# A two-layer fusion block: the first norm, linear attention, rotated keys, scores and router logits in a new order

### What does this kernel compute?

```python
h = concat([patches @ Wp + bp + pos, txt], axis=1)            # 8 x 192 x 64
z = layernorm(h)
alpha, beta, unary = z @ Wa.T, z @ Wb.T, z @ Wu.T + bu
scores = (alpha @ beta.T) * (1 - eye(N))                      # no softmax
h = h + (scores @ unary / N) @ W_r.T + z
z = layernorm(h)                                              # _L0_ffn_ref gets this
q, k, v = heads(rmsnorm(z) @ wq.T), heads(... wk.T), heads(... wv.T)
q, k = rope(q), rope(k)                                       # 4 query heads, 2 key heads of 16
x = z + softmax(causal(q @ k.T / 4)) @ v @ wo.T
flat = rmsnorm(x)
probs = softmax(flat @ router_w.T)                            # 8 experts, top 2, renormalised
h = h + x + sum_e weight_e * (silu(flat @ w1[e].T) * (flat @ w3[e].T)) @ w2[e].T
# layer 1: additive attention with tanh, then a mixture of experts with gelu, then a layer norm
```

### What does the change do?

The norm of a chunk is split into a subtraction of the mean and a scaling, and the scaling of a chunk is done an iteration later. The transposes, products and per-image sums of the linear attention follow chunk by chunk, and its second part runs in two halves of four images. The weight scaling (L565, L566) moves behind part of that. The second norm starts with the first half. Idle matmuls (`keep_busy`) stand at the head of the norm and between stages. Z's second scaling becomes one pass behind the second image's maxima. Scores start with the first keys, in swapped banks, and the nine idle matmuls before them are gone. The router logits follow by group.

```diff
+XB = (0, 1, 3, 3)
 # ScalarE
-            feature_major(TA, S["zT_mm"], S["zT"])
-            for q in range(PAIRS):
...
+            rows_in(0)
+            values_in(0)
+            rows_in(1)
+            values_in(1)
+            rows_in(2)
+            sums_in(0)
+            values_in(2)
+            rows_in(3)
+            products_in(0)
+            values_in(3)
+            sums_in(1)
+            products_in(1)
 # VectorE
-            norm(H, Z, "z1")
+            def centred(g):
+                t = slice(4 * g, 4 * g + 4)
+                return marked(V_.tensor_tensor(Z[:, t, :], H[:, t, :], bc(mv[:, t, 0], D), ALU.subtract))
+            def scaled(dst, factor, g):
+                t = slice(4 * g, 4 * g + 4)
+                return V_.tensor_tensor(dst[:, t, :], Z[:, t, :], bc(factor[:, t], D), ALU.mult)
+            for g in range(PAIRS + 1):
+                if g < PAIRS:
+                    seen(stats(H, g))
+                    seen(moments(g))
+                    variance(g)
+                    n_centred[g] = centred(g)
+                if g:
+                    seen(n_centred[g - 1])
+                    dve.wait_ge(S["rstd"], ROOT["z1"] + g)
+                    scaled(Z, rstd, g - 1).then_inc(S["z1"], 1)
...
+            weighted_values(0)
+            seen(weighted_values(1))
+            seen(diagonal(0))
+            own_values(0)
+            weighted_values(2)
             dve.wait_ge(S["ld_w64"], 16)
             V_.tensor_scalar(w64[0:D, q0:v1], w64[0:D, q0:v1], w("ln1")[0:D], None, ALU.mult)
             V_.tensor_scalar(w64[:, r0:w31], w64[:, r0:w31], w("ln2"), None, ALU.mult).then_inc(S["lnw_ready"], 1)
...
+            attended(0)
+            second_stats(0)
+            seen(weighted_values(3))
+            n_diagonal = diagonal(1)
+            queries_input(0)
+            seen(n_diagonal)
+            n_own = own_values(1)
+            second_stats(1)
+            seen(n_own)
+            attended(1)
+            queries_input(1)
+            second_stats(2)
+            second_stats(3)
+            queries_input(2)
+            queries_input(3)
             for g in range(PAIRS):
-                standard(H, Z, rstd, g).then_inc(S["z2"], 1)
                 dve.wait_ge(S["qk_mm"], g + 1)
...
             for b in range(B):
-                bk = 4 * (b % 2)
+                bk = 4 - 4 * (b % 2)
...
+                if b == 1:
+                    dve.wait_ge(S["rstd"], ROOT["z2"] + 1)
+                    V_.tensor_tensor(Z[:, :, :], Z[:, :, :], bc(rstd[:, :], D), ALU.mult).then_inc(S["z2"], 1)
 # TensorE
+            pe.wait_ge(S["gc_ready"], 1)
+            pe.wait_ge(S["ld_b"], 48)
+            keep_busy(9)
+            transposes(Z, S["z1"], S["zT_mm"], (0,))
+            keep_busy(2)
+            products(0)
+            transposes(Z, S["z1"], S["zT_mm"], (1,))
+            summed(0)
+            products(1)
+            transposes(Z, S["z1"], S["zT_mm"], (2,))
+            summed(1)
+            products(2)
+            transposes(Z, S["z1"], S["zT_mm"], (3,))
+            summed(2)
+            through_weights(0)
+            products(3)
+            others(0)
+            summed(3)
+            keep_busy(1, 0)
+            through_weights(1)
+            keep_busy(1, 0)
+            others(1)
+            keep_busy(4, 0)
...
             input_rows(0)
+            queries_keys_values(0)
             input_rows(1)
-            queries_keys_values(0)
+            keep_busy(2, 3)
+            queries_keys_values(1)
             input_rows(2)
-            queries_keys_values(1)
             input_rows(3)
             queries_keys_values(2)
             queries_keys_values(3)
...
-            keep_busy(9, 3)
-            pe.wait_ge(S["keys"], PAIRS)
             pe.wait_ge(S["vall"], 1)
-            for b in range(B):
+            pe.wait_ge(S["rope_cs"], PAIRS - 1)
+            scores(0)
+            pe.wait_ge(S["rope_cs"], PAIRS)
+            for b in range(1, B):
                 scores(b)
...
+            router_rows(0)
+            logits(0)
+            router_rows(1)
+            logits(1)
+            router_rows(2)
+            router_rows(3)
+            logits(2)
+            logits(3)
```

More of the change, by code:

```diff
@@ L353, in feature_major, with rows_in, values_in, sums_in @@
                     nc.scalar.copy(dst[0:D, g * CW:(g + 1) * CW], bank(g, D, CW)).then_inc(ready, 1)
-            feature_major(TA, S["zT_mm"], S["zT"])
-            for q in range(PAIRS):
+            def rows_in(q):
+                act.wait_ge(S["zT_mm"], q + 1)
+                nc.scalar.copy(TA[0:D, q * CW:(q + 1) * CW], bank(q, D, CW)).then_inc(S["zT"], 1)
+            def values_in(q):
                 act.wait_ge(S["gv_mm"], q + 1)
                 nc.scalar.copy(V[:, 4 * q:4 * q + 4, :], bank(4 + q, P, 4, 2 * D)[:, :, D:2 * D]).then_inc(S["v_sb"], 1)
[L360 to L365, removed]
+            def sums_in(half):
+                act.wait_ge(S["zv_mm"], half + 1)
+                nc.scalar.copy(ZV[:, 4 * D * half:4 * D * (half + 1)], bank(half, D, 4 * D)).then_inc(S["zv"], 1)
+            def products_in(half):
+                act.wait_ge(S["p_mm"], half + 1)
+                nc.scalar.copy(PB[0:D, 4 * half:4 * half + 4, :], bank(2 + half, D, 4, D)).then_inc(S["p_sb"], 1)
+            rows_in(0)
[10 more added lines that the diff above has]
+            products_in(1)
+            for g in range(PAIRS):
+                act.wait_ge(S["xT_mm"], g + 1)
+                nc.scalar.copy(TB[0:D, g * CW:(g + 1) * CW], bank(XB[g], D, CW)).then_inc(S["xT"], 1)
             act.wait_ge(S["v_mm"], 1)
@@ L370, in _ @@
                 act.wait_ge(S["mT_mm"], g + 1)
-                nc.scalar.copy(mT[:, 2 * g:2 * g + 2, :].rearrange("p b n -> p (b n)"), bank(g, 128, CW)).then_inc(S["mT"], 1)
+                nc.scalar.copy(mT[:, 2 * g:2 * g + 2, :].rearrange("p b n -> p (b n)"), bank(4 + g, 128, CW)).then_inc(S["mT"], 1)
             def squares(g):
@@ L559, in _, with weighted_values, diagonal, own_values @@
             dve.wait_ge(S["ld_txt"], 32)
-            norm(H, Z, "z1")
+            def centred(g):
[4 more added lines that the diff above has]
+                return V_.tensor_tensor(dst[:, t, :], Z[:, t, :], bc(factor[:, t], D), ALU.mult)
+            n_centred = {}
+            for g in range(PAIRS + 1):
[8 more added lines that the diff above has]
+                    scaled(Z, rstd, g - 1).then_inc(S["z1"], 1)
+            dve.wait_ge(S["z1"], PAIRS)
+            def weighted_values(q):
+                dve.wait_ge(S["v_sb"], q + 1)
+                return marked(V_.tensor_tensor(Y[:, 4 * q:4 * q + 4, :], bank(4 + q, P, 4, 2 * D)[:, :, 0:D],
+                                               Z[:, 4 * q:4 * q + 4, :], ALU.mult))
+            def diagonal(half):
+                t = slice(8 * half, 8 * half + 8)
+                return marked(V_.tensor_reduce(dg[:, t], Y[:, t, :], axis=X, op=ALU.add))
+            def own_values(half):
+                t = slice(8 * half, 8 * half + 8)
+                return marked(V_.tensor_tensor(Y[:, t, :], V[:, t, :], bc(dg[:, t], D), ALU.mult))
+            weighted_values(0)
[3 more added lines that the diff above has]
+            weighted_values(2)
             dve.wait_ge(S["ld_w64"], 16)
@@ L566, in _, with attended, second_stats @@
             V_.tensor_scalar(w64[:, r0:w31], w64[:, r0:w31], w("ln2"), None, ALU.mult).then_inc(S["lnw_ready"], 1)
[L567 to L576, removed]
-                dve.wait_ge(S["lo_mm"], q + 1)
[L578 to L583, removed]
+            def attended(q):
+                t = slice(8 * q, 8 * q + 8)
+                dve.wait_ge(S["lo_mm"], q + 1)
+                link(V_.tensor_tensor(Y[:, t, :], bank(2 + q, P, 8, D), Y[:, t, :], ALU.subtract))
+                dve.wait_ge(S["hz1"], 1)
+                V_.scalar_tensor_tensor(H[:, t, :], Y[:, t, :], 1.0 / N, HZ[:, t, :], ALU.mult, ALU.add).then_inc(S["h1"], 1)
+                dve.wait_ge(S["h1"], q + 1)
             def queries_input(g):
+                seen(n_centred[g])
                 dve.wait_ge(S["rstd"], ROOT["xn"] + g + 1)
-                standard(H, XN, r2, g).then_inc(S["xn"], 1)
-            for g in range(PAIRS):
+                scaled(XN, r2, g).then_inc(S["xn"], 1)
+            def second_stats(g):
                 t = slice(4 * g, 4 * g + 4)
@@ L595, in _ @@
                     V_.tensor_scalar(rstd[:, :], mv[:, :, 1], 1e-5, None, ALU.add).then_inc(S["var"], 1)
[L596 to L599, removed]
+                n_centred[g] = centred(g)
+            seen(count[0])
+            attended(0)
[13 more added lines that the diff above has]
+            queries_input(3)
             for g in range(PAIRS):
-                standard(H, Z, rstd, g).then_inc(S["z2"], 1)
                 dve.wait_ge(S["qk_mm"], g + 1)
@@ L649, in residual @@
             def residual(b):
+                dve.wait_ge(S["z2"], 1)
                 dve.wait_ge(S["pr_mm"], b + 1)
```

(54 more changed lines are left out.)

### Where does the old version spend its time?

One profiled execution on the slowest core, in us unless ns is written; L12 is line 12 of the kernel. 1 busy time (PEld: TensorE's weight loads), 2 busy tenths in 40 slices (PEclk: granted clock), 3 DMA queues, 4 the chain that ended last, 5 costly groups with the idle time before them and its releaser, 6 DMA issues.

```text
span 373.6 us, 6969 instructions
## 1 busy us (share of the span) xinstructions
PE 296.4 (79%) x2802; PEld 168.5 (45%) x2802; DVE 215.6 (58%) x686; ACT 151.5 (41%) x244; POOL 54.6 (15%) x67
## 2 busy tenths in 40 slices
PE   0727839888978779999998584989999999548990
PEld 0317725566867333333333351445555556223560
DVE  0073397792784756666679486034644637764356
ACT  1012111005442340232323212798888886557520
POOL 8236044202442000000012100000100001100022
PEclk9966758999995589999999856899999999878897
DMA  8999000000000000000000012000000000000001
GB/s 236 337 238 220 2 0 0 2 2 4 3 5 0 0 0 2 0 3 0 0 2 0 2 20 40 6 2 1 2 2 2 2 2 3 0 0 1 2 12 33
DMA packets 10259, 11.04 MB, mean 30 GB/s; under 512 B 8098, under 2 KB 8357, under 8 KB 9971
## 3 DMA queue, kind: packets, MB, share of 16 engines
q1 hardware_dynamic: 9072, 8.06, 9.1%
q10 hardware_dynamic: 819, 2.38, 1.8%
q0 software_dynamic: 336, 0.16, 0.3%
HBM read 10.06 MB, written 0.69 MB: 29 GB/s over the span
## 4 chain that ended last, share of the span: by engine, by line
PE 50%; DVE 22%; ACT 12%; issue 6%; POOL 6%; DMA 2%; POOLq 0%; SPq 0%; DVEq 0%; ACTq 0%
PE ps L223 46%; ACT SP_ L440 6%; DVE Z L536 3%; POOL rstd L292 2%; DVE up_sb L736 2%; DVE mx L620 2%; ACT LQ_ L460 2%; DVE stat L520 2%; DMA qrows<-qp 1%; PE ps L1274 1%; DVE mv L526 1%; DVE up_sb L740 1%; DVE mx L619 1%; ACT up_sb L397 1%; ACT SP_ L382 1%
## 5 line engine op out<-in xcount | busy, mean ns | idle before, releaser
L440 ACT ACTIVATE SP_<-ps 128x1152 f32<-128x1152 f32 x64 | 68.7, 1130 | 19.0 <-PE ps L223 18.9
L223 PE MATMUL ps<-TA,w 64*128 64x384 f32 (+1 forms) x240 | 61.8, 613 | 9.4 <-DVE SP_ L683 4.1
L292 POOL TENSOR_TENSOR rstd<-rstd,mhalf 96x4 f32<-96x4 f32 (+1 forms) x17 | 19.0, 1116 | 256.1 <-DVE rstd L531 256.1
L223 PE MATMUL ps<-RH,LQ_ 102*128 102x384 bf16 x192 | 40.6, 342 | 8.3 <-DMA LQ_<-qrows 6.7
L397 ACT ACTIVATE up_sb<-ps 128x384 f32<-128x384 f32 (+1 forms) x44 | 21.4, 489 | 56.8 <-PE ps L223 55.5
L223 PE MATMUL ps<-SP_,c 128*32 128x192 f32 x768 | 38.8, 336 | 1.5 <-DVE mT L803 0.6
L223 PEld LDWEIGHTS ps<-TA,w 64*128 64x128 f32 (+1 forms) x240 | 21.8, 212 | 29.1 <-issue 11.1
L223 PEld LDWEIGHTS ps<-SP_,c 128*32 128x32 f32 x768 | 22.9, 111 | 15.9 <-issue 10.9
L223 PEld LDWEIGHTS ps<-RH,LQ_ 102*128 102x128 bf16 x192 | 16.1, 101 | 28.7 <-issue 12.0
L736 DVE TENSOR_TENSOR up_sb<-up_sb,ps 128x384 f32<-128x384 f32 (+1 forms) x33 | 18.1, 549 | 13.6 <-ACT up_sb L397 13.4
L223 PE MATMUL ps<-up_sb,c 128*64 128x192 f32 (+1 forms) x176 | 24.0, 352 | 1.9 <-DVE up_sb L740 1.9
(11 more groups left out here) (234 smaller groups left out, 450.9 us busy)
## 6 DMA issues: line engine op xcount, KB each, us to landing
LQ_<-in_rep_dram SPq DMA_DIRECT2D x8, 576.0 KB, 20.1
w<-in_w_dram ACTq DMA_DIRECT2D x1, 1345.5 KB, 10.9
c<-in_c_dram SPq DMA_DIRECT2D x1, 1177.0 KB, 15.3
xP<-in_patches_dram SPq DMA_DIRECT2D x3, 256.0 KB, 4.2
xP<-in_patches_dram ACTq DMA_DIRECT2D x3, 256.0 KB, 6.7
out_dram<-Y SPq DMA_DIRECT2D x8, 48.0 KB, 1.6
qrows<-qp SPq DMA_DIRECT2D x2, 144.0 KB, 4.4
LQ_<-qrows SPq DMA_DIRECT2D x16, 18.0 KB
```

The costliest lines, as they stand in the source:

```text
L223: return nc.tensor.matmul(out_, lhsT, rhs, start=start, stop=stop, **k)
L292: nc.gpsimd.tensor_tensor(part, part, mhalf[:, 0:tiles], ALU.pow).then_inc(S["rstd"], 1)
L440: nc.scalar.activation(TH[:, r % 4, :, :], ps[:, 3 * (r % 2):3 * (r % 2) + 3, 0:CW], ACT.Tanh).then_inc(S["tanh"], 1)
```

### How fast was the old version?

| what | value |
|---|---|
| measured time, median of 3 runs | 376.37 us (376.06 to 377.1) |
| profiled execution, its time / its span | 375.3 us / 373.6 us |
| busy: PE / DVE / ACT / POOL | 296.4 / 215.6 / 151.5 / 54.6 us |
| granted TensorE clock, whole span | 0.876 of full |
| four bn_stats / four bn_aggr / variance (DVE) | 0.60 / 0.38 / 0.17 us |
| inverse root of one group (POOL) | 1.0 us |
| one DVE pass over 96 x 256 read from PSUM / over 96 x 1024 | 0.42 / 1.22 us |
| values, then queries and keys, of one group at full clock (PE) | 0.79 + 2.18 us |
| rotation of one group (DVE) | 0.56 + 1.01 us |
| maxima of one image (DVE) | 0.56 + 0.86 us |
| router logits of all groups (PE) | 5.31 us |

### What was expected?

The prediction took the kernel, where changed, as bound by a chain of short steps between VectorE, GpSimd, ScalarE and TensorE. 376.4 - 20 (front) - 3 (logits) = 353, with 1.5 us for the clock 354.5 us, range 349 to 361.

### Did it help?

The kernel now needs 4.3% less time.

The changed kernel took 359.65 us, median of 4 executions (359.07 to 363.82), against 376.74 us, median of 4 (376.06 to 377.22). That is 17 us less; the ratio is 0.957 with a 95% interval of 0.950 to 0.965. The prediction said 354.5 us, with a range of 349 to 361. On a second chip the same two kernels took 359.0 us (353.22 to 361.15) and 376.55 us, ratio 0.944 (0.936 to 0.952). Ratios are of the means of the fast executions alone; two of the four of the changed kernel on the second chip (361.15 and 360.47 us, over 1.5% above the fastest) are left out of its ratio. The profile from that chip is of the execution of 361.15 us. The executions of the changed kernel differ more among themselves than those of the kernel before; part of that is TensorE's granted clock, which is told of further down.

A forecast was written before the change was run, and what follows sets the result against it.

The forecast's parts named there:

- The norm: First norm: a chunk takes near 1.9 us in place of 2.6, so Z is whole at about 27, 3 us earlier.
- The linear attention: Overlaps the norm, then VectorE's queue of about 11 us: H whole at 38 for 48.6, last input rows 43 for 57.3.
- The rotations: Queries and keys: fourth rotation ends and first maximum starts at about 52, not 73.4; 21 us less, 20 net.
- the one pass over Z that moves among the maxima: Z's scaling, 1.65 us four times between the rotations, becomes one pass of 1.2 us among the maxima.
- two groups of 3 us behind the last input rows: TensorE's queries, keys and values take about 3.0 us per group at full clock; two groups remain behind the last input.
- The router logits: Of the 5.31 us block behind the last transposes, half moves ahead and a quarter hides a copy: about 3 us less.
- The clock: Two groups of projections: if added matmuls hold the clock only partly, 2 to 5 us come back; 1.5 us allowed.
- The rival: Half-clock phase moves into the 60 to 100 us stretch, doubling 36 us of TensorE work: 389 us; slower 0.02.

### Why was the prediction right, and where it was off?

**What made the kernel faster.** The measured 17 us (376.74 to 359.65) come from the front, the work ahead of the first row maximum of the scores, which the changed kernel reaches 35.28 us after the start of the copy into H, for 55.10: 19.8 us sooner. The main cause is the new order of VectorE's, TensorE's and GpSimd's work, not TensorE's clock. With the 19 idle matmuls taken out of the changed kernel, 15.2 of those 19.8 us remain, and the kernel takes 362.09 us where the old one took 375.06 on the same chip. With idle matmuls put into the old order, which then keeps full clock through its front, only 5.0 us are gained by then; the new order at full clock gains the other 14.9. The order itself has two parts. Weaving the linear attention into the norm and into halves of the images brings the last input rows of the queries 7.1 us forward (34.49 to 27.41 us behind the copy into H, both at full clock). Taking Z's scaling out of the rotations brings the first maximum another 7.6 us forward: put back there alone, the first maximum moves from 35.28 to 42.86. At most 1.8 of these 7.6 us are the clock, since VectorE there waits 1.79 us for matmuls at half clock. Starting the scores before the last keys is inside the steps: before, the first maximum came 2.5 us behind the last rotation, now it comes with it. How much of each part reaches the end of the kernel is less sure: 3.3 us with Z's scaling put back and 3.0 without the idle matmuls, where two profiles of the changed kernel itself differ by 2.8 us.

**The norm, expected whole at 27 us.** Right: its last scaling ends at 27.64 us, against 30.2, with 1.79 us between chunks in place of 2.58. The root of GpSimd, 1.1 us, hides behind the next chunk's statistics, but for the last one, for which VectorE waits 0.63 us.

**The linear attention, expected to be bound by VectorE alone, H whole at 38 and the input rows at 43 us.** H was whole at 41.6 and the last input rows came at 46.4. This step was off by 3.6 and 3.4 us, of which 0.7 is the later start of this trace. The missing term is TensorE's queue, which is served in order. From 27.9 to 33.7 us it works almost without a gap, products of the third and fourth chunk first, and the first half of the images ends behind them. VectorE waits 0.93 us for it. Two of VectorE's passes ahead of that wait also grew by 1.5 us together beside GpSimd's work (1.44 for 0.68 us and 1.17 for 0.42); had they not, the wait would have been longer by as much, as TensorE's matmuls in that stretch wait for neither. From there VectorE sets the pace, as was said: it is busy 4.79 of 5 us in each of the next stretches.

**The rotations, expected to end at 52 and the maxima to start there, 20 us gained net of the one pass over Z that moves among the maxima.** The price of two groups of 3 us behind the last input rows was right: TensorE's last two groups take 5.8 us with their transposes, ending at 52.8. The first maximum starts at 54.26, 2.3 us late, where the input rows were 3.4 us late, as the step from the one to the other took 7.9 us and not 9. Net of the new pass the attention ends 17.9 us sooner, not 20. The mis-sized term is the linear attention ahead of it; the pass among the maxima costs 1.21 us, as taken. One row was read wrong, without effect on the sum: the scaling between the rotations did not take 1.65 us four times, as the first of the four took 0.98.

**The router logits, expected to give 3 us when two groups of them move ahead of the last transposes.** The size was wrong by half or more. With the old order put back, the stretch from the last reciprocal to the maximum over the logits takes 12.90 us, with the new one 11.5 to 12.2: 0.7 to 1.4 us. The prediction counted the half of the block that moves ahead of the last transposes as free. But TensorE first has to do the last projection, so the first two groups of logits run at half clock from 95.1 to 99.3 us, each 1.45 us, and the last transposes, whose input is ready at 97.9, start at 99.33. The work moved ahead ran into the work that the end waits for.

**The clock, expected to cost 1.5 us in the projections.** It cost nothing there: the granted clock is 1.00 from 20 to 60 us. (In another run with the same front a late start at the head of the norm, where the idle matmuls themselves ran in part at half clock, cost 1.4 us by the first maximum.) It cost 2.4 us elsewhere, in the last mixture, where no instruction was changed: a run of 46 matmuls on its chain took 9.52 us, with the granted clock at 0.50 from 328 to 332 us, for 7.87 in the kernel before, and the stretch ahead of them took 9.4 us for 8.6. In another profile of the same kernel that loss was absent and 4.9 us were lost in the scores, where the clock was 0.50 from 60 to 70 us. The prediction had a place for the clock but put it where the change adds matmuls. The forecast of 354.5 us was low by 5 us. Between the two profiles the gain is 16.0 us, where the terms of the forecast gave 21.5 (20 and 3, less 1.5). Of these 5.5 us the front is 2.1, the logits are 1.6, and the other 1.8 are losses in parts that the change does not touch (2.4 us in the last mixture and 0.9 at the start of the first one, in place of the 1.5 us allowed). The loss in the last mixture goes with the lower clock in the rows above; the cause of the 0.9 us is open. The mechanism was the forecast one, the linear attention and the logits were mis-sized, and the measured time lies 1.4 us inside the upper end of the range.

**The rival, that the busier front only moves the half clock into the attention.** It did not happen in the first profile of the changed kernel, whose clock is 1.00 from 20 to 90 us. It did in part in the second, at 4.9 us and not 36 us, and in the two other profiles with the same front and the same scores: 3.4 us with the old order of the logits, 1.9 us with idle matmuls late in the kernel. In the one profile of the kernel before, the scores kept the full clock. Whether the new front brings this loss about is open, since the profiles without the idle matmuls and with Z's scaling put back did not have it either. The Trainium skill, page "TensorE: Matmul & The Clock Gate", Part 1, states two levels of the clock, half and full, and says of the number of matmuls that run slow at a start that "it's run-variable". The rows agree with two levels, and the variation reaches into the middle of a kernel here. The same part says that the ramp penalty, which is that of a start, is under 1% of a typical span. Falls in mid-kernel are another matter: on one chip four executions of the changed kernel took 353.22 to 361.15 us, with mean clocks of 0.912 to 0.890, a spread of 2.2%.

### What carries over to other kernels?

In a chain of short steps over several engines, look for work that stands in an engine's queue ahead of what the end waits for, though nobody needs it yet: one scaling moved from between four rotations into a later stage was worth 7.6 us at that point, more than the idle matmuls of the front. Idle matmuls pay where TensorE waits anyway (4.6 us by the first maximum here), and cost time when they stand ahead of work on the chain: 2.5 us for eight ahead of a small product, and about 1 us in one execution, where nine started late and ran in part at half clock. When work is moved earlier in an in-order queue, check what stands behind it: two groups of logits delayed the last transposes by 1.4 us.

### What did the runs show of the hardware that was not expected?

Some of VectorE's passes over SBUF, the memory on the chip, take longer beside some of GpSimd's. Four passes of 96 x 64 (`Z<-H,mv,rstd`) take 0.98 us while GpSimd rests, and 1.65 us in each of the three places where GpSimd adds the keys at the same time. Beside GpSimd's root of 16 columns four such passes kept their 0.98 us. In the changed kernel the scaling of 64 x 416 weights took 1.17 us beside GpSimd's fill of `mx`, against 0.42 before, and the product of 96 x 512 took 1.44 us beside GpSimd's addition, against 0.68 for its other half:

```profile
27.72 2.35 POOL L299 TENSOR_TENSOR XH<-H,Z 96x1024 f32<-96x1024 f32 x1 [0.60 <-DVE Z L589]
...
29.18 1.44 DVE L614 TENSOR_TENSOR Y<-XH,dg 96x512 f32<-96x512 f32 x1
...
30.02 1.79 POOL L300 MEMSET mx<- 96x2048 f32 x1
...
30.88 1.17 DVE L624 TENSOR_SCALAR w<-w 64x416 f32<-64x416 f32 x1
```

In the kernel before it was GpSimd's addition that took longer, 3.31 us for 2.35, while VectorE's scaling beside it kept its 0.92 us:

```profile
30.29 3.31 POOL L298 TENSOR_TENSOR XH<-H,Z 96x1024 f32<-96x1024 f32 x1 [1.09 <-DVE Z L536]
30.47 0.92 DVE L566 TENSOR_SCALAR w<-w 128x1368 f32<-128x1368 f32 x1
```

The Trainium skill, page "SBUF — State Buffer", "Who interferes with whom", says that a VectorE instruction with two inputs in SBUF contends with a GpSimd one that reads SBUF, and that VectorE's two-port modes contend with any. The rows that grew agree with both, though no run here shows in which mode an instruction was; the passes beside the root show no such wait. Passes that read PSUM kept their 0.41 us beside the same fill. So part of what the move of Z's scaling gained is that VectorE no longer works on it while GpSimd adds the keys: at most 2.0 us, three times 1.65 less 0.98; how much was not measured alone.

The clock can fall to half while TensorE is paced by another engine. In one execution it was busy 3.59 of 5 us ahead of the fall, which cost 4.9 us of 359; in another, busy 3.41 of 5 us at the same work, it kept its full clock.
